# Gates, value copies, cell sorting and shift arithmetic on other engines in a two-layer vision tower

**Profile.** How to read it: one execution, slowest core, us unless ns; L and a number is a source line. 1 busy time by engine, 2 the same in 40 slices (tenths; PEclk the granted TensorE clock), 3 DMA queues, 4 the chain that set the end, 5 groups by cost and what they waited for, 6 DMA issues and landing times.

```text
span 8247.4 us, 136637 instructions
## 1 busy us (share of the span) xinstructions
PE 7184.2 (87%) x45893; PEld 4177.5 (51%) x45893; DVE 5918.4 (72%) x10839; ACT 4073.6 (49%) x5175; POOL 1224.3 (15%) x989
## 2 busy tenths in 40 slices
PE   4688888899888889988888988888998888899887
PEld 3345555455555445555454555544555554455554
DVE  3667777776777776777777677777767777776776
ACT  1244455554445555445555544555544555554454
POOL 1101111111111110111111011111111111101111
PEclk8789899999999999999999999999999999999998
DMA  2111122122112212211212211221221122122112
GB/s 55 31 35 38 34 44 49 32 49 49 32 38 46 45 35 49 45 35 39 46 35 46 49 38 34 44 49 32 49 49 33 37 46 49 32 49 49 31 39 45
DMA packets 378835, 342.33 MB, mean 42 GB/s; under 512 B 124834, under 2 KB 368486, under 8 KB 377956
## 3 DMA queue, kind: packets, MB, share of 16 engines
q1 hardware_dynamic: 377956, 331.13, 18.3%
HBM read 215.26 MB, written 135.91 MB: 43 GB/s over the span
## 4 chain that ended last, share of the span: by engine, by line
PE 57%; DVE 24%; issue 9%; ACT 6%; POOL 1%; DVEq 1%; PEldq 0%; DMA 0%; ACTq 0%; SPq 0%; POOLq 0%
PE PS L2138 12%; PE PS L1820 7%; PE PS L1847 7%; PE PS L2043 7%; PE PS L1824 4%; PE PS L1810 4%; DVE decays L1386 3%; ACT big L1295 3%; DVE smax L1738 3%; PE PS L1952 2%; PE PS L2141 2%; PE PS L1865 2%; PE PS L1983 2%; DVE gated L1394 2%; DVE gated L1393 2%
## 5 line engine op out<-in xcount | busy, mean ns | idle before, releaser
L1738 DVE TENSOR_REDUCE smax<-PS 128x1 f32<-128x732 f32 (+1 forms) x2338 | 2114.8, 915 | 1202.1 <-PE PS L2141 778.0
L1295 ACT ACTIVATE big<-PS 128x732 f32<-128x732 f32 (+1 forms) x2304 | 1783.0, 777 | 2392.6 <-PE PS L2141 1562.9
L2138 PE MATMUL PS<-big 96*128 96x366 bf16 (+3 forms) x9284 | 2246.8, 337 | 384.9 <-DVE smax L1738 102.7
L2138 PEld LDWEIGHTS PS<-big 96*128 96x128 bf16 (+3 forms) x9284 | 817.3, 105 | 1690.7 <-issue 565.1
L2141 PE MATMUL PS<-negbig,identb 128*128 128x128 bf16 (+4 forms) x5416 | 1169.5, 217 | 0.0
L2043 PE MATMUL PS<-big,V 128*17 128x366 f32 (+1 forms) x9248 | 985.3, 502 | 45.9 <-issue 25.9
L999 POOL TENSOR_SCALAR V<-Vn 128x384 f32<-128x384 f32 x98 | 152.2, 1553 | 4104.7 <-ACT Vn L1187 3682.5
L2141 PEld LDWEIGHTS PS<-negbig,identb 128*128 128x128 bf16 (+1 forms) x5416 | 568.3, 105 | 169.3 <-issue 45.8
L1820 PE MATMUL PS<-xTE,w_in 128*128 128x366 f32 x816 | 353.9, 562 | 102.3 <-DVE smax L1738 87.2
L1295 ACT ACT_TABLE_LOAD x224 | 287.4, 1283 | 131.9 <-issue 109.6
L1952 PE MATMUL PS<-w_out,gated 128*128 128x192 f32 x1224 | 241.0, 363 | 94.0 <-PEq L1942 60.5
(11 more groups left out here) (286 smaller groups left out, 11437.5 us busy)
## 6 DMA issues: line engine op xcount, KB each, us to landing
big<-scr_qk SPq DMA_DIRECT2D x1188, 91.5 KB, 3.9
scr_qk<-decays SPq DMA_DIRECT2D x132, 411.8 KB, 3.3
scr_tok<-hX SPq DMA_DIRECT2D x34, 567.0 KB
scr_emb<-scr_tok SPq DMA_DIRECT2D x35, 546.8 KB
scr_h<-hY SPq DMA_DIRECT2D x33, 576.0 KB, 3.0
hX<-scr_h SPq DMA_DIRECT2D x32, 576.0 KB, 8.3
hX<-scr_base SPq DMA_DIRECT2D x32, 567.0 KB
inner<-scr_emb SPq DMA_DIRECT2D x34, 480.0 KB
```

The source lines that it names most:

```text
L1295: a.activation(halves(PT[0:w, GH * (n % 2) + hh, :]), pv.wide(job, w), ACT.Exp).then_inc(pv.free(job), 1)
L1738: v.tensor_reduce(smax[0:w, hd, j:j + 1], pv.wide(job, w), AX.XY, ALU.max).then_inc(pv.free(job), 1)
L2138: ins = t.matmul(pv.slot(job)[0:w, c, 0:CW], lhsT=left[0:n_rows, 128 * j:128 * j + w], rhs=right[0:n_rows, c0:c0 + CW], start=True, stop=l ...
```

**Timings so far.**

| | before |
|---|---|
| time, median of 3 runs | 8249.43 us |
| the profiled execution, time / span | 8249.99 / 8247.4 us |
| TensorE busy | 7184.2 us (87%) |
| VectorE busy | 5918.4 us (72%) |
| ScalarE busy | 4073.6 us (49%) |
| GpSimd busy | 1224.3 us (15%) |
| one pass of the loop, 4009 to 4253 us | 244 us |
| its stretch 4009 to 4068 us: TensorE / VectorE / ScalarE / GpSimd busy | 42.13 / 54.62 / 28.03 / 26.68 of 59 us |
| its other stretches, 4068 to 4253 us: TensorE / VectorE busy | 173.25 / 124.47 of 185 us |
| granted TensorE clock over the span | 0.912 |

**Task.**

```python
h = tokens(x)                                     # patches @ w + b, class tokens, positions
h = h + mamba(layernorm(h))                       # below
h = h + routed_ffn(layernorm(h))
h = h + attention(layernorm(h))                   # 12 heads of 16, softmax without most of the diagonal
h = h + tree_ffn(layernorm(h))

# mamba, the part that the change touches
delta = softplus(dt @ w_dt + b_dt)
dBu   = delta[..., None] * B[:, :, None, :] * u[..., None]
S     = cumsum(dBu * exp(min(-log_R, 20)))
y     = einsum('bln,bldn->bld', C, R * S) + u * D
out   = x + (y * silu(z)) @ w_out                 # silu(z) is the gate
```

**Patch.** The three multiplications by the gate go from GpSimd to VectorE, each placed after the next part's states. The three copies of values and the three copies that sort cells go from GpSimd to ScalarE (beats 5, 62 and 70, and 64). The arithmetic of the shifts, once for each of three groups of heads, has six operations instead of nine. GpSimd keeps the `du` products, the flag's maximum, the reciprocal square roots and one row of ones.

```diff
-Z_SCALAR = [(7, "aoT"), (27, "x4T"), (31, "gelu"), (33, "coefT")]
+Z_SCALAR = [(5, "vc2"), (7, "aoT"), (27, "x4T"), (31, "gelu"), (33, "coefT")]
-VAL_SCALAR = [(31, "v0"), (61, "v1")]
+VAL_SCALAR = [(31, "v0"), (61, "v1"), (62, "vc0"), (70, "vc1")]
-             (66, "e15c"), (66, "e15d"), (67, "main0a"), (67, "main0b"), (68, "main1a"), (69, "main1b"),
-             (69, "main2a"), (69, "main2b"), (70, "flag"), (72, "mix0"), (72, "mix1"), (72, "ln2")]
+             (66, "e15c"), (66, "e15d"), (67, "main0a"), (67, "main0b"), (68, "main1a"), (68, "gate0"), (69, "main1b"),
+             (69, "main2a"), (69, "gate1"), (69, "main2b"), (69, "gate2"), (70, "flag"), (72, "mix0"), (72, "mix1"),
+             (72, "ln2")]
-FRONT_SCALAR = [(66, "fb1"), (66, "fb2")]
+FRONT_SCALAR = [(64, "sort"), (66, "fb1"), (66, "fb2")]
...
 # GpSimd, y1_rest
-                if i is not None:
-                    sort_cells(i, pv)
                 g.wait_ge(end_ready, at(n, "end_ready", 1))
...
                 du(2)
-                for m in range(ND):
-                    g.wait_ge(pv.free(f"xz{ND + m}"), pv.freed(f"xz{ND + m}"))
+                if i is not None:
+                    g.wait_ge(du_ready, at(n, "du_ready", 3))
                     g.sem_inc(waits_apart, 1)
-                    g.wait_ge(main_ready, at(n, "main_ready", m + 1))
-                    g.tensor_tensor(gated[:, m, 0:T2], gated[:, m, 0:T2], zs[:, m, :], ALU.mult).then_inc(gate_ready, 1)
-                    if m == 0 and i is not None:
-                        g.wait_ge(ao_ready, at(i, "ao_ready", 3))
-                        g.sem_inc(waits_apart, 1)
-                        copy_values(1)
+                    ones_row(i)
...
 # ScalarE
+            def copy_values(group):
+                heads = slice(GH * group, GH * group + GH)
+                a.activation(V[:, :, heads, 0:DH], Vn[:, :, DH * GH * group:DH * GH * (group + 1)]
+                             .rearrange("p j (h d) -> p j h d", d=DH), ACT.Copy).then_inc(v_copied, 1)
...
+                yield "vc2"
+                if pv.places is BODY:
+                    a.wait_ge(ao_ready, at(n, "ao_ready", 1))
+                    a.sem_inc(waits_apart, 1)
+                    copy_values(2)
...
+                yield "sort"
...
+                    ins = a.activation(px[0:120, :, 64 * k:64 * k + 64].rearrange("p x (r s) -> p r x s", s=8),
+                                       px_raw[c][0:120].rearrange("p r (x s) -> p r x s", x=x), ACT.Copy)
...
 # VectorE
+                def gate(m):
+                    taken(f"xz{ND + m}")
+                    v.sem_inc(waits_apart, 1)
+                    v.wait_ge(main_ready, at(n, "main_ready", m + 1))
+                    v.tensor_tensor(gated[:, m, 0:T2], gated[:, m, 0:T2], zs[:, m, :], ALU.mult).then_inc(gate_ready, 1)
...
             def shifts(g, link):
-                part1, part2 = shift[:, :, g, 0:GH], shift[:, :, g, GH:2 * GH]
-                link(v.tensor_tensor(stot[:, :, heads], smax[:, heads, :].rearrange("p h j -> p j h"),
-                                     smid[:, :, heads], ALU.max))
-                link(v.tensor_scalar(stot[:, :, heads], stot[:, :, heads], -1.0, None, ALU.mult))
-                link(v.tensor_copy(mb[:, 0, :, heads], stot[:, :, heads]))
-                link(v.tensor_copy(part1, mb[:, 0, :, heads]))
-                link(v.tensor_tensor(stot[:, :, heads], stot[:, :, heads], part1, ALU.subtract))
-                link(v.tensor_copy(mb[:, 1, :, heads], stot[:, :, heads]))
-                link(v.tensor_copy(part2, mb[:, 1, :, heads]))
-                link(v.tensor_tensor(stot[:, :, heads], part1, part2, ALU.add))
-                v.tensor_tensor(smid[:, :, heads], smid[:, :, heads], stot[:, :, heads], ALU.add).then_inc(shift_ready, 1)
+                m, hi, lo = smid[:, :, heads], mb[:, 0, :, heads], mb[:, 1, :, heads]
+                link(v.tensor_tensor(stot[:, :, heads], smax[:, heads, :].rearrange("p h j -> p j h"), m, ALU.max))
+                link(v.tensor_scalar(hi, stot[:, :, heads], -1.0, None, ALU.mult))
+                link(v.scalar_tensor_tensor(lo, stot[:, :, heads], -1.0, hi, ALU.mult, ALU.subtract))
+                link(v.tensor_copy(shift[:, :, g, :].rearrange("p j (a h) -> p a j h", a=2), mb[:, :, :, heads]))
+                link(v.tensor_tensor(m, m, hi, ALU.add))
+                v.tensor_tensor(m, m, lo, ALU.add).then_inc(shift_ready, 1)
```

More of the change, by code:

```diff
@@ L180 @@
 ENDING = Places(all_jobs(Z_TENSOR), [BODY.before[k] + B * BODY.turns[k] for k in range(SLOTS)])
-LEADIN_LINKS = 8
+LEADIN_LINKS = 5
 TAIL_STEPS = 1 + 8 * ND
@@ L190 @@
     y1_links=33, y2_links=7, y1_pool_links=6, y2_pool_links=1, q_parts_out=32, k_parts_out=32, stack_in=192, h_out=16,
-    shift_ready=3, shift_out=48, shift_in=48, self_exp=3, last_exp=1, pv_done=18, pv_taken=3, v_copied=3, ao_ready=3, m_links=30,
+    shift_ready=3, shift_out=48, shift_in=48, self_exp=3, last_exp=1, pv_done=18, pv_taken=3, v_copied=3, ao_ready=3, m_links=21,
     hx_in=16, x4_moments=1, x4_rstd=1, x4_ready=6, tree_ready=1, tree_gelu=1, coef_ready=1, out_stored=32, z_links=17,
@@ L1045, in z_rstd, with ones_row @@
                 g.tensor_tensor(rsX[:, 0, :], rsX[:, 1, :], minus_half, ALU.pow).then_inc(x4_rstd, 1)
[L1047 to L1058, removed]
+            def ones_row(i):
                 g.wait_ge(cells_sorted, at(i, "cells_sorted", 1))
@@ L1074, in _ @@
             y1_head(1, second)
-            next_values(LEADIN, 0)
-            copy_values(0)
-            copy_values(1)
             y1_rest(1, View(LEADIN, 0), second)
             with g.Fori(0, B) as i:
-                g.wait_ge(ao_ready, at(i, "ao_ready", 1))
-                g.sem_inc(waits_apart, 1)
-                copy_values(2)
                 z_rstd(i)
@@ L1086, in _ @@
                 y1_head(i + 2, link)
[L1087 to L1090, removed]
                 y1_rest(i + 2, View(BODY, i), link, i)
@@ L1188, in values_scalar @@
                                  ACT.Copy).then_inc(pv.free(job), 1)
+                for group in range(2):
+                    yield f"vc{group}"
+                    for job in ("v0", "v1") if group == 0 else ():
+                        a.wait_ge(pv.free(job), pv.freed(job))
+                        a.sem_inc(waits_apart, 1)
+                    if pv.places is BODY:
+                        a.wait_ge(ao_ready, at(n - 1, "ao_ready", group + 2))
+                        a.sem_inc(waits_apart, 1)
+                    copy_values(group)
             def y2_scalar(n, pv):
@@ L1249, in front_scalar @@
             def front_scalar(i, pv):
+                yield "sort"
+                for job in ("v1", "k1"):
+                    a.wait_ge(pv.free(job), pv.freed(job))
+                    a.sem_inc(waits_apart, 1)
+                a.wait_ge(cells_in, at(i, "cells_in", 192))
+                a.sem_inc(waits_apart, 1)
+                for c, (px, k) in enumerate(((px_cell1, 0), (px_cell1, 1), (px_cell2, 0))):
+                    x = 8 if c == 2 else 7
+                    ins = a.activation(px[0:120, :, 64 * k:64 * k + 64].rearrange("p x (r s) -> p r x s", s=8),
+                                       px_raw[c][0:120].rearrange("p r (x s) -> p r x s", x=x), ACT.Copy)
+                ins.then_inc(cells_sorted, 1)
                 yield "fb1"
@@ L1444, in y1_vector @@
                     states(m)
+                    if m > 0:
+                        yield f"gate{m - 1}"
+                        gate(m - 1)
                     yield f"main{m}b"
                     outputs(m, y15)
+                yield f"gate{ND - 1}"
+                gate(ND - 1)
                 yield "flag"
```

**Forecast.** The prediction took VectorE's time from 4009 to 4068 us of a pass as the bound; its terms summed to about -4.2 us a pass, -135 us in 32 passes, giving 8115 us, range 8020 to 8220 us.

**Outcome.** Run time went down by 2.6%.

The changed kernel takes 8035.84 us (median of 4 runs, 8031.32 to 8042.19) against 8249.28 us (median of 4). The ratio is 0.9743, with a 95% interval of 0.9731 to 0.9755: 213 us faster. The forecast was 8115 us, 134 us faster, with a range from 8020 to 8220 us.

A forecast was written before the change was run, and what follows sets the result against it.

The forecast's parts named there:

- VectorE bounds the stretch in which the states are made, TensorE the rest: From 4009 to 4068 us of a pass VectorE, busy 54.62 of 59 us, sets the length; elsewhere TensorE does.
- The shifts fall from 7.4 to 1.8 us because the products start earlier: Shift arithmetic: step-size products no longer follow GpSimd's value copy and clear the shifts; six operations at about 0.3 us, -5.6 us.
- The scans save 2.8 us, the gates cost 2.7 us: On VectorE: three gate products at 0.91 us add 2.7 us; scans of parts two and three each save 1.4 us.
- The products collide with something else: 2.5 us put back: Operations ahead of the shifts: the earlier step-size products still collide with something there, +2.5 us a pass.
- One microsecond off at the end, since the last gate does not pass through GpSimd: End of the stretch: the last gate no longer passes through GpSimd, -1 us a pass.
- The copy at beat 5 could hold up ScalarE: Copy awaiting VectorE's division stalls ScalarE, products hit cumulative sums: pass 1 us longer, about 8280 us; slower by over 0.2%: 0.07.

**Why the prediction was right in its mechanism and a third short in size.**

The main cause of the 213 us: GpSimd makes its step-size products (step sizes times inputs and B) earlier, because a value copy that waits for ScalarE no longer stands in front of them. So they leave two places where they held VectorE up: the shifts, and the output products of part one. Moving that one copy behind the products, with the same work on every engine, gave 152 us; moving all copies and the cell sorting to ScalarE gave 186 us. The gates on top of that gave 12 us more (14 us alone), and six shift operations in place of nine the last 15 us. The 34 us between 152 and 186 us, of the other copies and the sorting, were not taken apart.

Point by point:

- *VectorE bounds the stretch in which the states are made, TensorE the rest.* It held: of the 6.65 us that a pass lost, 5.1 us came from the steps between the step-size sums and the sum behind the projection, 0.59 us of them behind the flag, where TensorE's projection sets the time.
- *The shifts fall from 7.4 to 1.8 us because the products start earlier.* They fell from 7.31 to 1.20 us, and with nine operations, clear of the products, they took 1.83 us. An operation on 24 elements took 0.18 us alone and 1.6 us when it had to wait for a product to end.
- *The scans save 2.8 us, the gates cost 2.7 us.* The scans went from 2670 to 1793 ns on average, 2.6 us for three; the gates took 0.92 us each and 0.45 us of waits for the scans ahead of them (15.4 us in 34 blocks). The two nearly cancel: with the gates alone moved, the steps from the first state product to the flag took 23.78 us against 23.72 us.
- *The products collide with something else: 2.5 us put back.* It was 3.4 us: the products of the short states went from 557 to 1555 ns (three a block), and one step-size sum waited 0.6 us.
- *One microsecond off at the end, since the last gate does not pass through GpSimd.* This was not there. The last gate had run on GpSimd beside VectorE's next sums, and VectorE was idle for only 0.17 us ahead of the flag.
- *The copy at beat 5 could hold up ScalarE.* It did not show: the rest of the pass became 1.56 us shorter.

The step that failed is the term for the third step-size product, which the sum did not have. Before, this product ran beside the output products of part one:

```profile
4042.68 2.69 POOL L1012 TENSOR_TENSOR gated<-inner 128x732 f32<-128x732 f32 x1 [7.36 <-issue]
4045.44 2.29 POOL L1015 TENSOR_TENSOR gated<-gated,BC 128x732 f32<-128x732 f32 x1
4043.87 2.27 DVE L1393 TENSOR_TENSOR gated<-decays,BC 128x732 f32<-128x732 f32 x1
4046.18 2.33 DVE L1394 SCALAR_TENSOR_TENSOR gated<-inner,Dp,gated 128x732 f32<-128x732 f32 x1
```

After, everything on GpSimd starts earlier; the product stretches the first state product (L1378) instead and has ended before the output products:

```profile
3943.22 1.73 POOL L1001 TENSOR_TENSOR gated<-inner 128x732 f32<-128x732 f32 x1 [6.89 <-issue]
3945.03 1.73 POOL L1004 TENSOR_TENSOR gated<-gated,BC 128x732 f32<-128x732 f32 x1
3945.42 2.11 DVE L1378 SCALAR_TENSOR_TENSOR decays<-decays,gated 128x732 f32<-128x732 f32 x1
3949.28 0.92 DVE L1386 TENSOR_TENSOR gated<-decays,BC 128x732 f32<-128x732 f32 x1
3950.24 0.98 DVE L1387 SCALAR_TENSOR_TENSOR gated<-inner,Dp,gated 128x732 f32<-128x732 f32 x1
```

In the averages that is 2.5 us in each of the 34 scan blocks (1371 to 915 ns and 1377 to 994 ns, three each), of which the state product gives back 0.7 us. I had followed GpSimd's earlier start only as far as the shifts. The second missing term lies outside VectorE's steps: 0.59 us between the flag and the projection's sum, and 1.56 us in the rest of the pass. Two other terms erred the opposite way: with nothing taken off at the end and 3.4 us put back, the sum would have been 2.3 us a pass, about 74 us. That the forecast came as near as it did is in part luck.

Part of that second term is TensorE's clock. The output projection's matmuls took 363 ns on average before,

```profile
L1952 PE MATMUL PS<-w_out,gated 128*128 128x192 f32 x1224 | 241.0, 363 | 94.0 <-PEq L1942 60.5 <-issue 22.6 <-DVE smax L1738 11.0
```

and after

```profile
L1953 PE MATMUL PS<-w_out,gated 128*128 128x192 f32 x1224 | 217.2, 338 | 55.2 <-issue 35.0 <-DVE smax L1743 10.4 <-PEq L1943 9.5
```

24 us in 34 blocks are 0.7 us each, which covers the 0.59 us behind the flag. Nearly all single matmuls of this group take 326 to 330 ns at the full clock (2.4 GHz) and about 527 ns in a stretch at half of it (1.2 GHz). In the pass whose rows are shown, the windows of a stretch at half the clock and of the projection's 36 matmuls were, before (us, busy of TensorE, weight loads, VectorE, ScalarE, GpSimd, then the granted clock, DMA share, GB/s):

```profile
4068.88:4072.29 3.41, 2.92 (x9) 2.92 (x10) 0.00 (x0) 1.28 (x1) 0.00 (x0) 0.50 0.03 7
4069.37:4076.91 7.54, 7.54 (x37) 7.54 (x38) 1.77 (x5) 1.28 (x1) 0.00 (x0) 0.81 0.01 3
```

and after:

```profile
3966.35:3969.77 3.42, 3.42 (x19) 1.34 (x17) 1.17 (x4) 0.78 (x1) 0.00 (x0) 0.50 0.00 0
3972.38:3978.49 6.11, 6.11 (x38) 6.11 (x39) 1.77 (x5) 1.28 (x1) 0.00 (x0) 1.00 0.02 5
```

In both passes TensorE had stood idle for about 3 us shortly before (until 4063.51 us and 3966.07 us). Before the change the slow stretch falls into the projection, after it ahead of the projection: the granted clock over the projection's matmuls was below 0.95 in 20 of 34 blocks before and in 6 of 34 after. Why the slow stretch comes sooner was not tried. What made the rest of the pass shorter is not settled by these runs: shifts of six operations instead of nine, tried alone, shortened it by some 0.6 us, the whole change without them by some 0.9 us.

The Trainium skill, page "SBUF — State Buffer", section "Who interferes with whom", says that a VectorE instruction with two SBUF inputs contends with a GpSimd instruction that reads SBUF, that whichever starts first holds the shared port for its whole length, and that `tensor_reduce` never contends. The traces agree on all three: a shift operation with two SBUF inputs, 0.18 us when clear, took 1.66 us beside a GpSimd product before the change; a GpSimd product that began 0.05 us after a VectorE scan took 3.16 us, while those that began clear of one took 1.7 us; and three reductions out of SBUF behind the short states' products took 2.69 us with a GpSimd product beside them after the change and 2.68 us with none before.

**What to carry to other kernels.**

When two engines slow each other, ask which instructions stand beside each other before asking which engine has too much to do: one copy moved behind the work that it delayed was worth 152 us, with no engine doing less. Look also at what an instruction in front waits for: the copy took 2.30 us, but its wait for ScalarE held the first product back by some 18 us. Many short operations in a row are bad neighbours of long GpSimd operations, since each pair of them can wait for a whole one: nine of 0.18 us became 7.3 us. And when an engine is to start earlier, follow all that it does afterwards, to the last instruction of its queue: here the third product brought 1.8 us a block that a sum up to the first collision leaves out.

**What the runs showed that I had not expected.**

Parts that overlap do not add up: six-operation shifts alone gave 121 us, copies on ScalarE alone 186 us, gates alone 14 us, 321 us in sum against 213 us together. The first two remove the same collisions: without the six-operation shifts the whole change loses 15 us, not 121 us. And 4.2 us of VectorE time taken out of each pass of the changed kernel, by cutting its step-size products short, arrived as 2.9 us (235.68 to 232.75 us from flag to flag), because the rest of the pass grew by 1.3 us. That the limit is passing from VectorE to the rest of the pass is one reading of this; it was not tried.
